# A selective-scan and expert layer on one core: the 1024-column product with B and the 1024-column scan as two instructions of 512 columns each

### What is the reference?

```python
def _selective_scan(u, dt, A, Bm, Cm, D):
    dA = jnp.exp(dt[..., None] * A)
    dBu = (dt * u)[..., None] * Bm[:, :, None, :]
    def step(h, inp):
        dA_t, dBu_t = inp
        h = dA_t * h + dBu_t
        return (h, h)
    ...
    y = jnp.einsum('lbdn,bln->bld', hs, Cm)
    return y + u * D
```

### What does the change do?

The product of one step becomes two instructions, one for each half of the channels. The first writes the middle bank, the second writes over B's row. The scan also becomes two instructions, over the middle bank and then over B's bank. Channel half 0 now always lies in the middle bank, while before the halves changed places with the parity of the step. A new semaphore, half_done, counts the scans of the middle bank, and the first product waits for that count instead of scan_done; scan_done is raised by the second scan, and dbu_ready rises twice in a step.

```diff
+        half_done = sem("half_done")
...
+                    b_row = ps[:, 2 - i % 2 * 2]
                     if stage != "first" or i >= 1:
-                        dve.wait_ge(scan_done, n - 1)
-                    low = 1 - i % 2
-                    b_row = ps[:, 2 * low].unsqueeze(1).broadcast_to([P, H, L])
-                    if low:
-                        nc.vector.tensor_tensor(ps[:, 1:3], dtu[:, s.par], b_row, ALU.mult).then_inc(dbu_ready, 1)
-                    else:
-
-                        nc.vector.tensor_tensor(ps[:, 1::-1], dtu[:, s.par, ::-1], b_row, ALU.mult).then_inc(dbu_ready, 1)
+                        dve.wait_ge(half_done, n - 1)
+                    nc.vector.tensor_tensor(ps[:, 1], dtu[:, s.par, 0], b_row, ALU.mult).then_inc(dbu_ready, 1)
+                    nc.vector.tensor_tensor(b_row, dtu[:, s.par, 1], b_row, ALU.mult).then_inc(dbu_ready, 1)
                     pieces(stage, s, 3 * i + 1)
                     dve.wait_ge(da_ready, n)
                     if stage != "first" or i >= 2:
                         dve.wait_ge(hc_ready, n - 2)
-                    dve.wait_ge(dbu_ready, n)
-                    nc.vector.tensor_tensor_scan(h[:, i % 2].rearrange("p h t -> p (h t)"),
-                                                 dA[:, i % 2].rearrange("p h t -> p (h t)"),
-                                                 ps[:, low:low + 2].rearrange("p h t -> p (h t)"), 0.0, ALU.mult,
+                    dve.wait_ge(dbu_ready, 2 * n - 1)
+                    nc.vector.tensor_tensor_scan(h[:, i % 2, 0], dA[:, i % 2, 0], ps[:, 1], 0.0, ALU.mult,
+                                                 ALU.add).then_inc(half_done, 1)
+                    dve.wait_ge(dbu_ready, 2 * n)
+                    nc.vector.tensor_tensor_scan(h[:, i % 2, 1], dA[:, i % 2, 1], b_row, 0.0, ALU.mult,
                                                  ALU.add).then_inc(scan_done, 1)
```

### What does the profiler show before the change?

How to read it: one execution, slowest core, us unless ns; L and a number is a source line. 1 busy time by engine, 2 the same in 40 slices (tenths; PEclk the granted TensorE clock), 3 DMA queues, 4 the chain that set the end, 5 groups by cost and what they waited for, 6 DMA issues and landing times.

```text
span 1241.3 us, 18156 instructions
## 1 busy us (share of the span) xinstructions
PE 1059.2 (85%) x5299; PEld 742.9 (60%) x5299; DVE 1078.1 (87%) x1086; ACT 903.2 (73%) x1472; POOL 1096.2 (88%) x680
## 2 busy tenths in 40 slices
PE   5497997979889898997979889797997979889886
PEld 3365665647556665665647566565765657566554
DVE  4588988989899898989989899898889989899895
ACT  4657787777877777786777877777787777877663
POOL 1489989899998989989898998989989898998995
PEclk9699999999999999999999999999999999999999
DMA  4234344353533444443353533444443353534441
GB/s 96 80 116 133 118 123 120 103 148 110 155 102 102 122 136 120 135 121 104 101 154 101 155 102 111 127 121 123 134 121 103 102 155 104 153 104 121 126 136 51
DMA packets 78326, 147.43 MB, mean 119 GB/s; under 512 B 9466, under 2 KB 27842, under 8 KB 78274
## 3 DMA queue, kind: packets, MB, share of 16 engines
q1 hardware_dynamic: 78274, 146.92, 40.7%
HBM read 141.12 MB, written 5.77 MB: 118 GB/s over the span
## 4 chain that ended last, share of the span: by engine, by line
DVE 38%; PE 35%; issue 16%; ACT 4%; POOL 3%; DVEq 2%; DMA 1%; POOLq 0%; SPq 0%; ACTq 0%
DVE h L864 18%; PE ps L892 8%; PE ps L919 7%; DVE ps L855 7%; PE ps L879 7%; DVE ps L858 7%; PE ps L1009 6%; PE ps L995 3%; PE ps L966 2%; PE ps L1018 2%; DVE dtu L736 2%; POOL hg L389 2%; POOL hC L437 1%; DVEq L675 1%; DVE gates_left L706 1%
## 5 line engine op out<-in xcount | busy, mean ns | idle before, releaser
L437 POOL TENSOR_TENSOR hC<-h,Cs 128x1024 f32<-128x1024 f32 x256 | 608.6, 2377 | 47.1 <-DVE h L864 42.8
L864 DVE TENSOR_TENSOR_SCAN h<-dA,ps 128x1024 f32<-128x1024 f32 x256 | 585.3, 2286 | 30.1 <-POOL hC L437 0.8
L600 ACT ACTIVATE dA<-dt,a_neg 128x511 f32<-128x511 f32 x512 | 341.2, 717 | 99.9 <-POOL dt L379 62.6
L389 POOL TENSOR_TENSOR hg<-relu_s,Gs 128x512 f32<-128x512 f32 x256 | 343.1, 1340 | 27.5 <-ACT relu_s L658 27.5
L879 PE MATMUL ps<-ident,hC 128*128 128x128 f32 x2062 | 272.5, 275 | 11.4 <-DVE hC L771 6.8
L879 PEld LDWEIGHTS ps<-ident,hC 128*128 128x128 f32 x2062 | 243.0, 142 | 62.0 <-issue 34.0
L1009 PE MATMUL ps<-hg,val_sb 128*128 128x512 f32 x512 | 263.0, 596 | 6.1 <-POOL hg L389 6.1
L892 PE MATMUL ps<-xnT,key_t 128*128 128x512 f32 x768 | 245.4, 428 | 14.4 <-DVE outb L757 14.4
L1018 PE MATMUL ps<-bc,pick_b 96*128 96x512 f32 x256 | 167.8, 655 | 92.9 <-DVE h L864 92.7
L658 ACT ACTIVATE relu_s<-ps 128x512 f32<-128x512 f32 x256 | 151.6, 592 | 70.6 <-PE ps L892 67.7
L855 DVE TENSOR_TENSOR ps<-dtu,ps 128x1024 f32<-128x1024 f32 x128 | 157.2, 1228 | 9.9 <-DVE h L864 0.5
(11 more groups left out here) (111 smaller groups left out, 1159.8 us busy)
## 6 DMA issues: line engine op xcount, KB each, us to landing
Cs<-c_rows SPq DMA_DIRECT2D x128, 512.0 KB, 3.9
Gs<-g_rows SPq DMA_DIRECT2D x256, 256.0 KB, 4.3
xt<-in_L_attn_x_dram SPq DMA_DIRECT2D x16, 256.0 KB, 3.0
out_dram<-outb SPq DMA_DIRECT2D x16, 256.0 KB, 2.8
g_rows<-gT SPq DMA_DIRECT2D x16, 64.0 KB, 1.6
c_rows<-rows SPq DMA_DIRECT2D x16, 32.0 KB, 1.6
hC<-in_L_attn_in_proj_w_dram SPq DMA_DIRECT2D x1, 256.0 KB, 3.0
hC<-n_L_attn_out_proj_w_dram SPq DMA_DIRECT2D x1, 128.0 KB
```

Source lines behind the costliest of these rows:

```text
L389: nc.gpsimd.tensor_tensor(hg[:, i % 4], relu_s[:, i % 4], Gs[:, i // 2 % 2, i % 2], ALU.mult).then_inc(hg_ready, 1)
L437: nc.gpsimd.tensor_tensor(hC[:, i % 4], h[:, i % 2], c_row, ALU.mult).then_inc(hc_ready, 1)
L600: last = nc.scalar.activation(dA[:, i % 2, hh, 1:L], dt[:, s.par, hh, 1:L], ACT.Exp, scale=a_neg[:, hh, i:i + 1])
L864: nc.vector.tensor_tensor_scan(h[:, i % 2].rearrange("p h t -> p (h t)"), dA[:, i % 2].rearrange("p h t -> p (h t)"), ps[:, low:low + 2].r ...
```

### How fast was the old version?

| what | value |
|---|---|
| time, median of 3 runs | 1243.11 us (1242.81 to 1245.26) |
| time of the profiled execution | 1243.04 us |
| its span | 1241.3 us |
| PE busy | 1059.2 us (85%) |
| DVE busy | 1078.1 us (87%) |
| ACT busy | 903.2 us (73%) |
| POOL busy | 1096.2 us (88%) |
| scan, DVE L864, 256 of 128x1024 | 585.3 us, 2286 ns each |
| product with B, DVE L855 and L858, 128 of 128x1024 each | 157.2 and 156.7 us, 1228 and 1225 ns each |
| product with C, POOL L437, 256 of 128x1024 | 608.6 us, 2377 ns each |
| gate, POOL L389, 256 of 128x512 | 343.1 us, 1340 ns each |

### What happened to the run time?

The kernel now needs 0.84% less time.

| | before | after |
|---|---|---|
| time, median | 1244.09 us (1242.81 to 1245.26, 4 runs) | 1234.16 us (1231.45 to 1234.51, 4 runs) |
| ratio | | 0.9916, 95% interval 0.9897 to 0.9935 |
| span of the profiled execution | 1241.3 us | 1232.8 us |

The account below looks back on a forecast made before the run. VectorE, GpSimd and TensorE were taken to limit the kernel in turns. Savings of 0.7 and 0.3 us, 1.0 us x 16 sequences, took 16 us off 1243, giving 1227; the forecast was 1228 us, range 1216 to 1241.

Parts of the forecast that it names:

- A step of 3.44 us: VectorE's stretch: two half products at 0.58 us and two half scans at 1.14 make a step, 0.31 us less than 3.75.
- GpSimd needs 3.57 us for a step: Steady stretch: GpSimd's own pace lets only 0.18 of VectorE's 0.31 us gain per step stay.
- About 0.7 us per sequence: Some 4 steps ahead of GpSimd's full stretch, each keeping 0.18 us of gain.
- 0.3 us around dtu and the statistics: Products and scans there, leading into TensorE's stretch, were to save about 0.3 us per sequence.
- Nothing in the sum for TensorE's stretch: A third of the sequence was taken as TensorE's; the summed 1.0 us per sequence includes no gain there.
- The way to the other side: Halves issued across waits do not overlap: 0.1 us more on some 110 chain steps, 1254 us; chance of slower 0.08.

### Why was the prediction right, and which of its terms were off?

The forecast was that the time falls, by 15 us with a range that held the 1234.16 us measured; it fell by 9.9 us, from 1244.09. The main cause is the one that was forecast: before the change, each product waited for the scan just ahead and each scan for the product just ahead, and these two round trips through a semaphore inside VectorE cost more than the halving of the instructions adds. With both halves in flight a step of VectorE takes 3.42 us instead of 3.75. With the split kept and only the old order of waits put back, the step is 3.76 us and the kernel takes 1253.37 us against 1247.31 before.

The size is near in part by luck: the stretch for which the forecast summed 1.0 us a sequence gave 0.26, some 4 us in all, and 0.41 us a sequence came from a stretch for which it summed nothing.

Point by point:

- **A step of 3.44 us, built from the slots of unrelated instructions** (0.58 us for 512 columns of product, 1.14 for a half scan). Right: 0.59, 0.59, 1.13, 1.11, together 3.42. A recorded duration (0.69, 1.21) isn't the price of an instruction; the distance from start to start of unwaited neighbours is.
- **The Trainium skill, "VectorE: DVE Perf Modes", section "The DRAIN you can't avoid"**, says that the next instruction doesn't start until the pipe is empty, that a semaphore after each costs nothing extra (measured there on copies), and that an instruction that is not held starts earlier. This case agrees with the last: behind waits that are already met an instruction starts 0.08 to 0.10 us before the recorded end of the one ahead. It agrees with the middle one for raising a semaphore, which each of the four halves does, and not for waiting on it: with the same four instructions, waiting for the one just ahead made the step 3.76 us, waiting for the last but one 3.42. The advice of its section "Rules for kernel authors" to minimize the count of instructions, not semaphores, would have forecast a slower kernel here (512 more instructions); the measurement decides.
- **GpSimd needs 3.57 us for a step, so that only 0.18 us of VectorE's gain stays in each.** This is not how GpSimd held the kernel. 35 of 104 uninterrupted steps of VectorE take 3.56 to 3.58 us after the change, but with GpSimd's gate cut to half of its columns (about 3.0 us a step) 22 of 104 still do, and the stretch with the steps that did get shorter stayed at 14.64 us; what makes the 22 longer isn't shown. In two steps behind the row of B VectorE runs at 3.42 us, ahead of GpSimd's pace. GpSimd holds VectorE at another place, which the forecast didn't have: VectorE's product of dt and xc, which makes dtu and both of whose inputs lie in SBUF, and GpSimd's product with C don't run side by side. In four kernels with the two overlapping, dtu ended 1.08 or 1.09 us after GpSimd's product had ended, whenever it had started (1.40, 1.45, 1.69 and 2.43 us long); with GpSimd idle beside it it takes 1.20. So GpSimd's stretch of 27 us without a wait ahead of it is passed on to VectorE there, and all of the 0.49 us a sequence that the lighter gate gave is dtu's 1.20 us in place of 1.69.
- **The Trainium skill, "SBUF — State Buffer", section "Who interferes with whom"**, says that a VectorE instruction with two SBUF inputs contends with a GpSimd instruction that reads SBUF, and that the one that comes later is blocked for the whole of the other. The trace agrees: dtu ends 1.08 us behind GpSimd's end against 1.20 alone, and the gate that comes behind takes 2.27 us instead of 1.28.
- **About 0.7 us per sequence, from four steps ahead of GpSimd's full stretch, and 0.3 us around dtu and the statistics.** This is the term that was mis-sized: from the row of B (VectorE's bc, which holds the rows that TensorE spreads) to the statistics of the next sequence's normalization a sequence gets 0.26 us shorter (37.31 to 37.05), not 1.0, and from the statistics to the low part of xn2T, the input of the convolution, it gets 0.10 longer. The four steps were too many: after the change GpSimd waits for VectorE twice there, 1.98 and 0.20 us, and then for nobody. ScalarE, which the forecast left out, closes the same stretch: the three steps of VectorE behind the row of B get 0.84 us shorter together (3.57, 3.42 and 3.42 us for 3.75 each), and then VectorE waits 0.79 us for dA, in each of 15 sequences, since dA stands behind three 1024-column instructions on ScalarE.
- **Nothing in the sum for TensorE's stretch.** Wrong, in the good direction: between the low part of xn2T and the row of B a sequence is 0.41 us shorter. VectorE empties the bank of one convolution half (xc) before TensorE writes the other; before the change it did so late, at 598.54, and TensorE's row starts behind it. After the change xc ends at 593.40, and TensorE doesn't wait. VectorE's row and TensorE's two of before, then of after:

```profile
597.88 0.66 DVE L714 SCALAR_TENSOR_TENSOR xc<-tanh_then_log,ps 128x512 f32<-128x512 f32 x1
597.63 0.94 PE L892 MATMUL ps<-xnT,key_t 128*128 128x512 f32 x3
598.60 3.06 PE L919 MATMUL ps<-xn2T,conv_t 128*128 128x512 f32 x12
...
592.74 0.66 DVE L715 SCALAR_TENSOR_TENSOR xc<-tanh_then_log,ps 128x512 f32<-128x512 f32 x1
593.13 0.95 PE L890 MATMUL ps<-xnT,key_t 128*128 128x512 f32 x3
593.91 2.94 PE L917 MATMUL ps<-xn2T,conv_t 128*128 128x512 f32 x12
```

  From start to start 0.97 us became 0.78. That is 0.19 of the 0.41; 0.12 is the step behind the gates; where the last 0.10 lies isn't shown.
- **The way to the other side** (two more fixed parts of about 0.15 us with no overlap, 1254 us). It didn't happen with the change, since the halves do overlap across waits that are already met. That the kernel with the old order of waits took 1253.37 us is near it by chance only: its step was 3.76 us, where this way out needs 3.85, and the kernel before took 1247.31 us beside it.

Where the rest of the gain went: the change took 0.33 us from most steps of VectorE, and a sequence kept 0.55 us. In the stretch from the row of B to the statistics GpSimd and ScalarE both hold it. With one rounding copy on ScalarE left out (1.1 us) a sequence shortens by 0.05 us, since dtu then takes 2.43 us; with half of the columns of GpSimd's gate left out (0.55 us a step) by 0.49; with both by 1.46, to 1203 us. The same two reliefs without the change gave nothing, 1251 us: there VectorE itself was the limit. So the change moved the limit from VectorE to GpSimd and ScalarE, and is worth 10 us because they stood right behind. Whether the wait for dA, the blocked dtu and the steps at 3.57 us account for all that is missing isn't shown.

### What carries over to other kernels?

Where an engine does two dependent instructions in turn, A, B, A, B, each waiting for the one just ahead, cut each in two and order them A0, A1, B0, B1, so that every wait is for the last but one; the gain is the round trips, 0.2 us here, plus the overlap, together 0.33 us a step, and splitting without moving the waits lost 0.5% here. Size such a gain from start-to-start distances of unwaited neighbours, and then ask of each engine, not only the busiest, how far behind it stands in that stretch: with two engines side by side as the next limit, relieving one alone gave 0.05 or 0.49 us a sequence here, and only both together, 1.46 us, showed what was there. And read from the turn, not from the steps, what a shorter step is worth: those that GpSimd had made longer came down by 0.15 us, and their stretch stayed as long as it was.

### What did the runs show of the hardware that was not expected?

In some sequences TensorE's clock drops for a while, with no difference in the kernel's work, and when the drop falls on the 16 diagonal matmuls shown below the sequence is 1.6 us longer. Two turns of the kernel before, each 14 us ahead of and behind the statistics (busy us of PE, its weight loads, DVE, ACT, POOL, then the granted clock, DMA share and GB/s):

```profile
484.00:498.00 14.00, 9.32 (x46) 5.84 (x45) 13.47 (x14) 7.94 (x16) 13.86 (x7) 1.00 0.24 78
498.00:512.00 14.00, 12.11 (x75) 9.20 (x74) 13.42 (x13) 11.03 (x22) 13.25 (x13) 1.00 0.47 145
558.00:572.00 14.00, 9.40 (x47) 5.96 (x46) 13.53 (x17) 8.11 (x16) 13.78 (x7) 1.00 0.27 81
572.00:586.00 14.00, 12.12 (x67) 9.78 (x66) 12.91 (x11) 9.63 (x20) 13.32 (x12) 0.88 0.46 144
...
503.15 1.95 PE L995 MATMUL ps<-diag_d,xc 128*128 128x128 f32 x16
...
576.92 3.50 PE L995 MATMUL ps<-diag_d,xc 128*128 128x128 f32 x16
```

In the second the granted clock of the stretch is 0.88 instead of 1.00, part of it at 1.2 instead of 2.4 GHz, and the 16 diagonal matmuls take 3.50 us instead of 1.95. Ahead of the drop TensorE had been busy 9.40 of 14 us, and 9.32 where no drop came. The profiles had, of the last 13 turns, 2 that were so much longer before the change, 3 with it, 6 with the old waits, 4 with ScalarE relieved, 1 with GpSimd relieved, 7 (and three lengthened elsewhere) before with both reliefs and none with the change and both reliefs. A drop alone is not enough: in the kernel before three more turns had one (granted clock 0.983 or 0.984 over the turn) and lost 0.2 to 0.3 us, and with the change and both reliefs three turns at 0.976 were as long as the others, 71.8 us. What decides when it drops isn't shown by these runs; it is worth as much as 15 us between two profiles here, so turns at full clock were compared first.
